# Causal mask on the diagonal tiles: two short TensorE products per head instead of a VectorE product

## The chip, the cores and the metric

The kernel runs on all 8 cores of one Trainium2 chip. Each core has its own part of the batch (2 of 16 sequences) and no core waits for another. The metric is the device time of the slowest core in microseconds.

## The reference

One transformer layer in float32, for x of shape (16, 2048, 1024), 16 heads of 64:

```python
x = x + _L0_attn_ref(_layernorm(x), Wq, Wk, Wv, Wo, gamma, beta)
x = x + _L0_ffn_ref(_layernorm(x), w_gate, w_up, w_down)

# inside _L0_attn_ref
scores = jnp.einsum('bhse,bhte->bhst', q, k)
causal = jnp.tril(jnp.ones((S, S), dtype=bool))
scores = jnp.where(causal, scores / jnp.sqrt(jnp.float32(E)), jnp.float32(-jnp.inf))
attn = jax.nn.softmax(scores, axis=-1)
out = jnp.einsum('bhst,bhte->bhse', attn, v)
# then y = x + heads @ Wo, and a second layernorm with gamma and beta;
# the FFN is silu(x @ wg.T) * (x @ wu.T) @ wd.T with int32 weights times 1/127
```

## The kernel before

Each core works on its two sequences as eight chunks of 512 queries; chunks 0 to 3 are the first sequence, 4 to 7 the second. Chunk g has `ntiles(g)` = 4, 8, 12 or 16 tiles of 128 keys. The attention phase runs over all chunks, in a chunk over 8 pairs of heads, in a pair over the tiles `tau`; one (chunk, pair, tile) is a step, and there are 640 steps. The last four tiles of every pair lie on the diagonal. There the columns that no query needs are left out, so that a diagonal step is 512, 384, 256 or 128 columns wide, and only its first 128 columns need a mask. That makes 8 chunks x 8 pairs x 4 = 256 diagonal steps.

The work of a step:

- `scores(step)` on TensorE (L517): two products, one for each head of the pair, with 64 rows of contraction each. They stand in the two row halves of the array (`tile_position=(64 * h, 0)`) and run side by side. The result, keys by queries, goes to one of two PSUM pairs, `spair`. Then the semaphore `sc` counts.
- On ScalarE (L931): one exponential over both heads into one of four buffers `pb`; it waits for `sc`, and for `av` where `pb` is still in use, and counts `ex`.
- On VectorE (L806), on diagonal steps alone: `pb[:, :, 0:128]` is multiplied by the triangle `mask`, for both heads in one instruction; it waits for `ex` and counts `mk`.
- `values(t)` on TensorE (L537): four products with 32 output rows each, in the four column quarters of the array, that run side by side; they wait for `ex`, and on diagonal steps for `mk`. Where a pair begins (`tau == 0`) they also wait for `anc`, the copy of the last pair's result out of bank `p4` by VectorE (L788). `sums(t)` (L550) adds up the denominators for two steps.

The order on each engine is fixed. TensorE's program goes by duos of two steps: scores(2m), scores(2m+1), then a portion of other work, then values(2m-2), values(2m-1), sums(2m-2). The portion comes from the hand-written table `SLOTS`: projections `q`, `k`, `v`, the output projection `w` (all L439), transposes `t` (L500), normalisations `b` (L481). Their results are taken out of the banks `p6` and `p7` by ScalarE (L892, L900) or VectorE (L655 to L701). VectorE's program follows the same duos: first the copy of a finished pair's result, then the masks of the duo's steps 2m-2 and 2m-1, then what the duo's portion ended, with the layer norms of earlier chunks among it. VectorE takes its instructions strictly in that order.

The feed-forward phase follows: for each of 8 chunks 24 gate and 24 up products of eight matmuls (L580, L586), and 8 down products of 24 matmuls (L601).

The constants stand in one table `cb`, sent by two GpSimd DMAs: columns 0 to 359 (triangle, identity, ones) ahead of all weights, and columns 360 to 1383 (`esel`, the selection matrices of `b`) behind the weights of q, k and v.

Of the kernel before, what the change touches and what calls it, by code (L numbers as in the profile page):

```python
# [8 lines left out]
F32 = mybir.dt.float32  # L9
BF16 = mybir.dt.bfloat16  # L10
# [3 lines left out]
ALU = AluOpType  # L14
# [11 lines left out]
NPB = 4  # L26
# [66 lines left out]
TAIL_ACT = {5: "f0", 8: "g0 f1", 11: "g1 f2", 14: "g2 f3", 17: "g3"}  # L93

SEMS = """d_cf d_gb d_cb d_ce d_xin d_xr0 d_xr1 d_xr2 d_x1s0 d_x1s1 d_x1s2 d_z2s d_wo d_zi0 d_zi1
d_wd0 d_wd1 d_wd2 d_xf0 d_xf1 d_xf2 d_o0 d_o1 d_o2 ex sc av mk anc sfo sln inv fmm fed fea sq bnd st1
rln r1 zd st3 r3 xb xbv vs vx st2 r2 z2d tev gmm umm silu hm dmm oadd""".split()
Sems = namedtuple("Sems", SEMS)

# [26 lines left out]
NSTEP = first_step(NCH)  # L126
NDUO = NSTEP // 2
TILE_OF = [(g, pr, tau) for g in range(NCH) for pr in range(8) for tau in range(ntiles(g))]
# [62 lines left out]
def kent(seq, c, p):  # L191

    if seq == 0:
        return c * 8 + p
    return ((0, 1, 8, 9, 16, 17, 24, 25), (2, 3, 4, 5, 6, 7, 10, 11),
            (12, 13, 14, 15, 18, 19, 20, 21), (22, 23, 26, 27, 28, 29, 30, 31))[c][p]
# [36 lines left out]
def build_program():  # L233
# [7 lines left out]
    dwu = nc.dram_tensor("wu", [NHC, 128, D], I32, kind="ExternalInput")  # L241
    dwd = nc.dram_tensor("wd", [NHC, 128, D], I32, kind="ExternalInput")
    dgb = nc.dram_tensor("gb", [128, 2 * D], F32, kind="ExternalInput")
    dcb = nc.dram_tensor("cb", [128, 1384], F32, kind="ExternalInput")
    dcf = nc.dram_tensor("cf", [128, 138], F32, kind="ExternalInput")
    dx1 = nc.dram_tensor("x1", [2 * SEQ, D], F32, kind="Internal")
    dz2 = nc.dram_tensor("z2", [2 * SEQ, D], BF16, kind="Internal")
# [4 lines left out]
    def at(name, shape, dtype, offset):  # L252
        return nc.alloc_sbuf_tensor_at(name, shape, dtype, offset=base + offset)
# [9 lines left out]
    qb = at("qb", [128, QRING, 512], BF16, 139264)  # L263
# [9 lines left out]
    inv = at("inv", [128, 512], BF16, 210944)  # L273
    sqb = at("sqb", [128, 5, 512], BF16, 211968)

    cb = at("cb_s", [128, 1384], BF16, 217088)
    cf = at("cf_s", [128, 138], F32, 219872)
    small = at("small", [128, 118], F32, 220448)

# [15 lines left out]
    sg = [at("sg%d" % i, [128, 512], F32, 211968 + 2048 * i) for i in range(2)]  # L295
    zi = [at("zi%d" % i, [128, D], BF16, 172032 + 2048 * i) for i in range(2)]

    mask = cb[:, 0:128]
    ident = cb[:, 128:256]
    heads32 = cb[:, 256:288]  # L300
    head_a = cf[:, 134:138]
    head_b = cf[:, 0:4]
    neg16 = cf[:, 4:132]
# [17 lines left out]
    def onesw(pr):  # L321
        return cb[:, 295 - pr:327 - pr]

    def esel(pr):
        return cb[:, 360 + 128 * pr:488 + 128 * pr]

    def qent(g, p):
        return (8 * g + p) % QRING
# [35 lines left out]
    with ExitStack() as stack:  # L364
# [52 lines left out]
        def _(pe):  # L417
# [27 lines left out]
            def fill(g, kind, i, lo, hi):  # L445
                if not here(g, kind, i):
                    return
                f = GROUP_NO[g, kind, i]
                if lo == 0 and f > 2:
                    emptied(f - 2)  # L450
                bank = fbank[f % 2]
                if kind in ("q", "k"):
                    w = wq if kind == "q" else wk
                    if lo == 0 and g <= 0 and chunk_of(g, kind, i) == 0:
                        pe.wait_ge(d_w[i + (8 if kind == "k" else 0)], 16)
                    if lo == 0 and (kind, i) == ("q", 0):
                        all_emptied(GROUP_NO[g, "t", 3])
                    project(lambda dc: w[:, i, dc, :], lambda dc: zt[:, dc, :], lo, hi, bank)
                elif kind == "v":
                    half, t = divmod(i, 4)  # L460
                    if lo == 0 and g <= 0 and chunk_of(g, kind, i) == 0:
                        for j in range(4):
                            pe.wait_ge(d_w[16 + 4 * half + j], 16)
                    project(lambda dc: zt[:, dc, 128 * t:128 * t + 128],
                            lambda dc: wv[:, half, dc, :], lo, hi, bank)
                elif kind == "w":
                    t, half = divmod(i, 2)
                    if lo == 0 and i == 0:
                        all_emptied(GROUP_NO[g, "b", 7])
                        if g == 1:  # L470
                            pe.wait_ge(S.d_wo, 128)
                    project(lambda p: an[:, aent(g - 1, p), 128 * t:128 * t + 128],
                            lambda p: wo[:, p, 512 * half:512 * half + 512], lo, hi, bank)
                elif kind == "b":
                    if i == 0:
                        pe.wait_ge(S.inv, g)
                        if g == 1:
                            pe.wait_ge(S.d_ce, 16)
                    for j in range(4):
                        r = slice(32 * j, 32 * j + 32)  # L480
                        last = pe.matmul(bank[r, :], esel(i)[:, r], inv[:], start=True, stop=True,  # L481
                                         tile_position=(0, 32 * j), skip_group_check=True)
                    last.then_inc(S.fmm, 1)
                elif kind in ("nq", "nk"):
                    first = 4 * norm_no(chunk_of(g, kind, i), kind, i)
                    pe.wait_ge(S.sq, first + 4)
                    for j in range(4):
                        last = pe.matmul(bank[32 * j:32 * j + 32, :], heads32, sqb[:, (first + j) % 5, :], start=True,
                                         stop=True, tile_position=(0, 32 * j), skip_group_check=True)
                    last.then_inc(S.fmm, 1)  # L490
                elif kind == "s":
                    pe.wait_ge(S.vs, n("vs", 4 if chunk_of(g, kind, i) % 4 else 3))
                    pe.matmul(bank[:, 0:8], neg16, bexp[:, 8 * i:8 * i + 8], start=True,
                              stop=True).then_inc(S.fmm, 1)
                elif kind == "t":
                    if lo == 0:
                        pe.wait_ge(S.zd, 4 * (g + 1) + i + 1)
                    tb = bank[:].bitcast(BF16)
                    for dc in range(2 * lo, 2 * hi):
                        last = pe.transpose(tb[:, 128 * dc:128 * dc + 128],  # L500
                                            zb[:, i, 128 * dc:128 * dc + 128], ident)
                    if hi == 4:
                        last.then_inc(S.fmm, 1)

            def scores(step):
                g, pr, tau = TILE_OF[step]
                w, off = width(g, tau)
                if step == first_step(g):
                    all_emptied(GROUP_NO[g - 1, "v", 3])
                elif (pr, tau) == (4, 0):  # L510
                    all_emptied(GROUP_NO[g, "s", 1])
                if step >= 2:
                    pe.wait_ge(S.ex, step - 1)
                ke, qe, c = kent(g // 4, tau // 4, pr), qent(g, pr), 128 * (tau % 4)
                for h in range(2):
                    r = slice(64 * h, 64 * h + 64)
                    last = pe.matmul(spair[step % 2][:, h, 0:w], kb[r, ke, c:c + 128],  # L517
                                     qb[r, qe, off:off + w], start=True, stop=True,
                                     tile_position=(64 * h, 0), skip_group_check=True)
                last.then_inc(S.sc, 1)  # L520

            def values(t):
                g, pr, tau = TILE_OF[t]
                w, off = width(g, tau)
                pe.wait_ge(S.ex, t + 1)
                if tau >= 4 * (g % 4):
                    pe.wait_ge(S.mk, n("mk"))
                if (pr, tau) == (4, 4 * (g % 4)):
                    all_emptied(GROUP_NO[g, "v", 7])
                if tau == 0 and t > 0:  # L530
# [76 lines left out]
        def _(v):  # L607
# [170 lines left out]
            z_of(0, 3)  # L778
            for kind, i in ended(-1, 0):
                after(-1, kind, i)  # L780
            v.wait_ge(S.d_cb, 16)
            for m in range(NDUO + 2):
                if m >= 2:
                    t = 2 * m - 3
                    g, pr, tau = TILE_OF[t]
                    if tau == ntiles(g) - 1:
                        v.wait_ge(S.av, t + 1)
                        v.tensor_copy(an[:, aent(g, pr), :], p4[:]).then_inc(S.anc, 1)  # L788
                        if pr == 7:
# [7 lines left out]
                            v.tensor_tensor(total[0:64, lo:512], p5[0:64, lo:512], odd[0:64, lo:512],  # L797
                                            ALU.add).then_inc(S.sfo, 1)
                            n("sfo")
                for t in (2 * m - 2, 2 * m - 1):  # L800
                    if 0 <= t < NSTEP:
                        g, pr, tau = TILE_OF[t]
                        if tau >= 4 * (g % 4):
                            v.wait_ge(S.ex, t + 1)
                            p = pb[t % NPB][:, :, 0:128]
                            v.tensor_tensor(p, p, mask.unsqueeze(1).broadcast_to([128, 2, 128]),  # L806
                                            ALU.mult).then_inc(S.mk, 1)
                if m < NDUO:
                    g = TILE_OF[2 * m][0]
                    for kind, i in ended(g, m - first_step(g) // 2):  # L810
# [140 lines left out]

        @block.gpsimd
        def _(g_):
            g_.dma_start(cb[:, 0:360], dcb[:, 0:360]).then_inc(S.d_cb, 16)

            def heads_of(w, i):
                return w[:, i, :, :].rearrange("p a b -> p (a b)")
# [2 lines left out]
            for half in range(2):  # L960
# [4 lines left out]
                for i in range(4):  # L965
                    g_.dma_start(wv[:, half, 2 * i:2 * i + 2, :].rearrange("p a b -> p (a b)"),
                                 dwv[4 * half + i, :, :]).then_inc(d_w[16 + 4 * half + i], 16)
            g_.dma_start(cb[:, 360:1384], dcb[:, 360:1384]).then_inc(S.d_ce, 16)
            for i in range(8):
                g_.dma_start(wo[:, i, :], dwo[i, :, :]).then_inc(S.d_wo, 16)  # L970

# [137 lines left out]
def _host_inputs(inputs):  # L1109
# [23 lines left out]
    m["wu"] = by_hidden(inputs["L0_ffn_w_up"])  # L1133
    m["wd"] = np.ascontiguousarray(np.asarray(inputs["L0_ffn_w_down"]).T.reshape(NHC, 128, D))

    cbv = np.zeros((128, 1384), dtype=np.float32)
    cbv[:, 0:128] = np.triu(np.ones((128, 128), dtype=np.float32))
    cbv[:, 128:256] = np.eye(128, dtype=np.float32)
    cbv[0:64, 256:272] = 1.0
    cbv[64:128, 272:288] = 1.0  # L1140
    cbv[:, 295] = 1.0
    cbv[:, 303:360] = 1.0
    for pr in range(8):
        cbv[pr, 360 + 128 * pr:424 + 128 * pr] = 1.0
        cbv[32 + pr, 424 + 128 * pr:488 + 128 * pr] = 1.0
    m["cb"] = cbv
    cfv = np.zeros((128, 138), dtype=np.float32)
    for j in range(4):
# [25 lines left out]
```

## Time and profile before

| | |
|---|---|
| time, median of 3 runs | 2019.79 us (2016.82 to 2020.14) |
| time of the profiled execution | 2018.68 us |
| its span on the slowest core, first to last instruction | 2017.1 us |
| spans of the 8 cores | 2010.6 to 2017.1 us |
| busy: TensorE, VectorE, ScalarE | 1905.1, 811.7, 870.7 us |
| attention phase (first to last product of the steps) | about 61 to 998 us |
| feed-forward phase | about 998 to 2017 us |

In a timeline row the first number is the start, the second how long the group lasts from its first start to its last end, x4 is the number of instructions in it, and the bracket tells how long the engine had stood idle and what ended that. A matmul's duration includes its way through the array, so the next one starts long before it ends; the pace of TensorE is read from starts. PEld is the load of the stationary operand.

### The profile page before, as it was taken

Reading aid. Unit: us, or ns where it says so; the run is one execution under the profiler, and the core shown is the slowest. Engines: PE = TensorE matmul, PEld = TensorE weight load, DVE = VectorE, ACT = ScalarE, POOL = GpSimd, SP = SyncE. Lnnn points to the kernel's source line nnn. Section 1 sums busy time; section 2 is a strip of 40 time slices with the busy share of each in tenths; the row PEclk is TensorE's granted clock in tenths of the full one; section 3 lists DMA queues with packets and bytes.
Section 4 is the critical chain, followed back from the end, with each engine's and each line's share of the span. In section 5 each row is a group of like instructions: output and inputs, shape, how many; then the busy total and the mean of one; then the engine's idle time right before and its main releaser. Section 6 shows DMA issues by size and latency. Waiting matters only on the chain.

```text
span 2017.1 us, 47627 instructions; the slowest of 8 cores (2010.6 to 2017.1 us)
## 1 busy us (share of the span) xinstructions
PE 1905.1 (94%) x18592; PEld 838.2 (42%) x18592; DVE 811.7 (40%) x1443; ACT 870.7 (43%) x1249; POOL 78.9 (4%) x134
## 2 busy tenths in 40 slices
PE   4899999999988999998799999999999999999999
PEld 2444343333433344433244444444444444444444
DVE  3345648547574765734664122121221222212121
ACT  2587787888647777788732010110101101011010
POOL 3000000000000000102100000000000000000000
PEclk9999999999989999999999999999999999999999
DMA  9712404114141320466845302103020020201101
GB/s 195 129 34 51 131 25 122 57 33 122 49 128 64 106 76 23 130 114 114 188 93 116 99 1 68 37 6 100 1 83 23 16 89 6 79 22 32 63 0 53
DMA packets 65447, 145.05 MB, mean 72 GB/s; under 512 B 7248, under 2 KB 23888, under 8 KB 65232
## 3 DMA queue, kind: packets, MB, share of 16 engines
q1 hardware_dynamic: 46512, 101.80, 15.4%
q0 software_dynamic: 18720, 40.21, 12.2%
q8 instruction: 156, 2.56, 0.5%
q14 instruction: 59, 0.48, 0.1%
HBM read 115.07 MB, written 41.94 MB: 78 GB/s over the span
## 4 chain that ended last, share of the span: by engine, by line
PE 79%; ACT 6%; issue 6%; DVE 5%; DMA 3%; POOL 0%; ACTq 0%; DVEq 0%; SPq 0%; POOLq 0%
PE p L439 17%; PE s L580 17%; PE p L601 16%; PE s L586 16%; PE s L517 6%; ACT pb L931 5%; PE p L537 4%; PE p L550 2%; DMA wv_s<-wv 2%; DVE small L612 1%; DMA xr<-bet 1%; DVE yb L678 1%; PE p L481 1%; ACT vb L900 1%; PE p L500 1%
## 5 line engine op out<-in xcount | busy, mean ns | idle before, releaser
L931 ACT ACTIVATE pb<-s,small 128x1024 bf16<-128x1024 f32 (+3 forms) x640 | 592.8, 985 | 134.1 <-PE s L517 131.9
L943 ACT ACTIVATE sg<-s 128x512 f32<-128x512 f32 x192 | 114.7, 597 | 832.5 <-PE s L580 832.5
L580 PE MATMUL s<-z2t,fw 128*128 128x512 bf16 x1536 | 364.2, 380 | 0.0
L586 PE MATMUL s<-z2t,fw 128*128 128x512 bf16 x1536 | 362.8, 379 | 0.0
L601 PE MATMUL p<-fw,hb 128*128 128x512 bf16 x1536 | 332.8, 379 | 0.0
L832 DVE TENSOR_TENSOR hb<-sg,s 128x512 bf16<-128x512 f32 x192 | 132.2, 688 | 490.7 <-PE s L586 474.6
L517 PE MATMUL s<-qb,kb 64*128 64x512 bf16 (+3 forms) x1280 | 195.5, 353 | 38.4 <-ACT pb L931 32.0
L580 PEld LDWEIGHTS s<-z2t,fw 128*128 128x128 bf16 x1536 | 150.0, 98 | 183.2 <-issue 4.5
L586 PEld LDWEIGHTS s<-z2t,fw 128*128 128x128 bf16 x1536 | 150.3, 98 | 181.2
L601 PEld LDWEIGHTS p<-fw,hb 128*128 128x128 bf16 x1536 | 150.3, 98 | 181.2
L537 PE MATMUL p<-pb,vb 128*32 128x512 bf16 (+3 forms) x2560 | 177.7, 351 | 18.7 <-DVE pb L806 12.9
L846 DVE SCALAR_TENSOR_TENSOR xr<-p,xr 128x512 f32<-128x512 f32 x64 | 44.3, 692 | 271.2 <-PE p L601 271.2
L439 PE MATMUL p<-wv_s,zt 128*32 128x512 bf16 x2048 | 128.3, 385 | 14.3 <-DMA wv_s<-wv 7.3
L439 PE MATMUL p<-zt,wk_s 128*32 128x512 bf16 x2048 | 130.4, 389 | 4.4 <-ACT kb L900 1.9
L517 PEld LDWEIGHTS s<-qb,kb 64*128 64x128 bf16 x1280 | 55.2, 93 | 185.5 <-issue 180.3
L439 PE MATMUL p<-zt,wq_s 128*32 128x512 bf16 x2048 | 128.7, 392 | 3.2 <-DVE zt L661 3.2
L439 PE MATMUL p<-wo_s,an 128*32 128x512 bf16 x2048 | 126.0, 380 | 2.5 <-DVE zt L661 1.5
L550 PE MATMUL p<-pb,cb_s 128*32 128x512 bf16 (+3 forms) x1280 | 119.3, 350 | 0.8 <-DVE an L797 0.8
L537 PEld LDWEIGHTS p<-pb,vb 128*32 128x32 bf16 x2560 | 71.0, 96 | 92.7 <-issue 38.6
L439 PEld LDWEIGHTS p<-wv_s,zt 128*32 128x32 bf16 x2048 | 50.2, 97 | 70.4 <-issue 32.5
L439 PEld LDWEIGHTS p<-zt,wk_s 128*32 128x32 bf16 x2048 | 51.7, 98 | 66.9 <-issue 30.6
L806 DVE TENSOR_TENSOR pb<-pb,cb_s 128x256 bf16<-128x256 bf16 x256 | 65.8, 285 | 33.9 <-ACT pb L931 31.7
(67 smaller groups left out, 1109.2 us busy)
## 6 DMA issues: line engine op xcount, KB each, us to landing
xr<-x SPq DMA_DIRECT2D x67, 512.0 KB, 4.5
x<-xr SPq DMA_DIRECT2D x32, 512.0 KB, 2.9
o<-xr SPq DMA_DIRECT2D x32, 512.0 KB, 2.7
xin<-x SPq DMA_DIRECT2D x29, 512.0 KB, 3.7
xr<-bet POOLq DMA_DIRECT2D x24, 512.0 KB, 4.7
z<-z2b SPq DMA_DIRECT2D x32, 256.0 KB, 2.5
zi<-z SPq DMA_DIRECT2D x128, 64.0 KB, 3.5
fw<-wg POOLq DMA_DIRECT2D x24, 256.0 KB, 15.9
```

What stands on the lines that cost most here:

```text
L439: last = pe.matmul(bank[r, :], w_of(dc)[:, r], rhs_of(dc), start=(dc == 0), stop=(dc == 7), tile_position=(0, 32 * j), skip_group_check=True)
L517: last = pe.matmul(spair[step % 2][:, h, 0:w], kb[r, ke, c:c + 128], qb[r, qe, off:off + w], start=True, stop=True, tile_position=(64 * h, ...
L537: pe.matmul(p4[r, off:off + w], vb[:, ve, hc:hc + 32], pb[t % NPB][:, j // 2, 0:w], start=(tau == 0), stop=end, tile_position=(0, 32 * j), ...
L550: last = pe.matmul(p5[32 * j:32 * j + 32, off:off + w], onesw(pr), pb[(t + k) % NPB][:, h, 0:w], start=(pr == 0 and tau == 0), stop=(pr == ...
L580: last = pe.matmul(gbank[hc % 2], wg[hc][:, 128 * dc:128 * dc + 128], z2t[c % 2][:, dc, :], start=(dc == 0), stop=(dc == 7))
L586: last = pe.matmul(ubank[hc % 2], wu[hc][:, 128 * dc:128 * dc + 128], z2t[c % 2][:, dc, :], start=(dc == 0), stop=(dc == 7))
L601: last = pe.matmul(dbank[j % 2][:], hb[hc][:, 128 * t:128 * t + 128], wd[hc][:, 512 * half:512 * half + 512], start=(hc == 0), stop=(hc == ...
L806: v.tensor_tensor(p, p, mask.unsqueeze(1).broadcast_to([128, 2, 128]), ALU.mult).then_inc(S.mk, 1)
L832: v.tensor_tensor(hb[hc][:], sg[hc % 2][:], ubank[hc % 2], ALU.mult).then_inc(S.hm, 1)
L846: v.scalar_tensor_tensor(y, dbank[j % 2][:], 1.0 / (127.0 * 127.0), y, ALU.mult, ALU.add).then_inc(S.oadd, 1)
L931: a.activation(pb[step % NPB][:, :, 0:w], spair[step % 2][:, :, 0:w], ACT.Exp, bias=bias[g % 2][:, pr:pr + 1], scale=0.125).then_inc(S.ex, 1)
L943: a.activation(sg[hc % 2][:], gbank[hc % 2], ACT.Silu, scale=1.0 / 127.0).then_inc(S.silu, 1)
```

## The change

On a diagonal step `scores` is no longer complete after its two products. Behind them stand four more, into the same banks and adding to what is there: for each half of the masked 128 columns (`part`), and for each head, one product with 64 rows of contraction and 64 columns. The stationary operand `later_keys[part]` has 64 rows and 128 columns of 0 and 1, the moving operand `far` is a 64 by 64 lower triangle of -32768. A key that lies behind its query gets a sum of at least one -32768 added to its score, and its exponential is 0. The VectorE product, its semaphore `mk` and the wait of `values` on it are gone. `esel` is stored in 32 columns for each selection rather than in 128, and `cb` shrinks from 1384 to 1064 columns, of which the first DMA now brings 552 instead of 360.

```diff
-        dcb = nc.dram_tensor("cb", [128, 1384], F32, kind="ExternalInput")
+        dcb = nc.dram_tensor("cb", [128, 1064], F32, kind="ExternalInput")
...
-    mask = cb[:, 0:128]
+    far = cb[:, 360:424]
+    later_keys = [cb[:, 0:128], cb[:, 424:552]]
...
-                        last = pe.matmul(bank[r, :], esel(i)[:, r], inv[:], start=True, stop=True,
+                        last = pe.matmul(bank[r, :], esel(i + 8 * (j // 2)), inv[:], start=True, stop=True,
...
+                diagonal = tau >= 4 * (g % 4)
                 for h in range(2):
                     r = slice(64 * h, 64 * h + 64)
                     last = pe.matmul(spair[step % 2][:, h, 0:w], kb[r, ke, c:c + 128],
-                                     qb[r, qe, off:off + w], start=True, stop=True,
+                                     qb[r, qe, off:off + w], start=True, stop=not diagonal,
                                      tile_position=(64 * h, 0), skip_group_check=True)
+                for part in range(2 if diagonal else 0):
+                    for h in range(2):
+                        r = slice(64 * h, 64 * h + 64)
+                        last = pe.matmul(spair[step % 2][:, h, 64 * part:64 * part + 64], later_keys[part][r, :],
+                                         far[r, :], start=False, stop=True, tile_position=(64 * h, 0),
+                                         skip_group_check=True)
                 last.then_inc(S.sc, 1)
...
                 pe.wait_ge(S.ex, t + 1)
-                if tau >= 4 * (g % 4):
-                    pe.wait_ge(S.mk, n("mk"))
...
-                for t in (2 * m - 2, 2 * m - 1):
-                    if 0 <= t < NSTEP:
-                        g, pr, tau = TILE_OF[t]
-                        if tau >= 4 * (g % 4):
-                            v.wait_ge(S.ex, t + 1)
-                            p = pb[t % NPB][:, :, 0:128]
-                            v.tensor_tensor(p, p, mask.unsqueeze(1).broadcast_to([128, 2, 128]),
-                                            ALU.mult).then_inc(S.mk, 1)
...
-            g_.dma_start(cb[:, 0:360], dcb[:, 0:360]).then_inc(S.d_cb, 16)
+            g_.dma_start(cb[:, 0:552], dcb[:, 0:552]).then_inc(S.d_cb, 16)
...
-            g_.dma_start(cb[:, 360:1384], dcb[:, 360:1384]).then_inc(S.d_ce, 16)
+            g_.dma_start(cb[:, 552:1064], dcb[:, 552:1064]).then_inc(S.d_ce, 16)
```

TensorE's program at the beginning of the attention phase, before: `s` is the PSUM pair, each row of scores is one step's two products, and the words in brackets are the semaphores that the instruction waits for.

```order
L517 MATMUL s<-qb,kb 128x256 [waits ex]
L517 MATMUL s<-qb,kb 128x256
L517 MATMUL s<-qb,kb 128x128 [waits ex]
L517 MATMUL s<-qb,kb 128x128
L439 MATMUL p<-zt,wq_s 32x512 [waits fea,d_w7]
L439 MATMUL p<-zt,wq_s 32x512 x31
L439 MATMUL p<-zt,wk_s 32x512 [waits fea,d_w12]
L439 MATMUL p<-zt,wk_s 32x512 x31
L537 MATMUL p<-pb_61,vb 32x512 [waits ex,mk]
L537 MATMUL p<-pb_61,vb 32x512 x3
```

The same place now; the lines have moved by a few numbers (scores are L520, the new products L526, values L544).

```order
L520 MATMUL s<-qb,kb 128x256 [waits ex]
L520 MATMUL s<-qb,kb 128x256
L526 MATMUL s<-cb_s 128x64 x4
L520 MATMUL s<-qb,kb 128x128 [waits ex]
L520 MATMUL s<-qb,kb 128x128
L526 MATMUL s<-cb_s 128x64 x4
L441 MATMUL p<-zt,wq_s 32x512 [waits fea,d_w7]
L441 MATMUL p<-zt,wq_s 32x512 x31
L441 MATMUL p<-zt,wk_s 32x512 [waits fea,d_w12]
L441 MATMUL p<-zt,wk_s 32x512 x31
L544 MATMUL p<-pb_61,vb 32x512 [waits ex]
L544 MATMUL p<-pb_61,vb 32x512 x3
```

Every diagonal step has gained four products directly behind its own two and ahead of everything else, and the values no longer wait for `mk`. VectorE's program in the first pairs, before:

```order
L806 TENSOR_TENSOR pb_63<-pb_63,cb_s 128x2x128 [waits ex]
L806 TENSOR_TENSOR pb_64<-pb_64,cb_s 128x2x128 [waits ex]
L685 TENSOR_REDUCE small<-p 128x1 [waits fmm]
L788 CAST an<-p 128x512 [waits av]
L806 TENSOR_TENSOR pb_61<-pb_61,cb_s 128x2x128 [waits ex]
L806 TENSOR_TENSOR pb_62<-pb_62,cb_s 128x2x128 [waits ex]
L612 BN_STATS small<-xin 128x6 [waits d_xin,st1]
```

And now:

```order
L692 TENSOR_REDUCE small<-p 128x1 [waits fmm]
L794 CAST an<-p 128x512 [waits av]
L619 BN_STATS small<-xin 128x6 [waits d_xin,st1]
L619 BN_STATS small<-xin 128x6
L626 BN_AGGR small<-small 128x2 [waits bnd]
```

The pairs of masks between the other instructions are gone, and with them their waits for `ex`; the rest stands in the same order.

## Rows read from the trace of the kernel before

**Rows 1.** The page: the span, and the chain that ended last, by engine.

```profile
span 2017.1 us, 47627 instructions; the slowest of 8 cores (2010.6 to 2017.1 us)
...
PE 79%; ACT 6%; issue 6%; DVE 5%; DMA 3%; POOL 0%; ACTq 0%; DVEq 0%; SPq 0%; POOLq 0%
```

**Rows 2.** Stages chunk 4 and chunk 7: length, busy time (instructions) by engine, clock.

```profile
core 7: us, PE busy (x) PEld busy (x) DVE busy (x) ACT busy (x) POOL busy (x), PEclk, DMA share, GB/s
...
516.00:614.60 98.60, 82.94 (x1368) 38.37 (x1366) 64.11 (x128) 51.00 (x99) 3.96 (x4) 0.95 0.33 98
...
850.60:997.80 147.20, 124.19 (x1718) 47.72 (x1718) 73.56 (x129) 127.27 (x146) 26.52 (x51) 1.00 0.73 135
```

**Rows 3.** Waits, 61 to 1000 us: total us, times, longest.

```profile
ACT pb L931 <- PE s L517: 131.9, 187, 2.8
...
PE s L517 <- ACT pb L931: 32.0, 79, 0.9
...
PE p L537 <- DVE pb L806: 12.9, 13, 2.6
PE p L537 <- DVE an L788: 5.3, 5, 2.2
...
PE p L439 <- DVE zt L661: 3.8, 3, 2.3
```

**Rows 4.** Groups by line and shape: the mask. Busy, mean ns, idle before.

```profile
L806 DVE TENSOR_TENSOR pb<-pb,cb_s 128x256 bf16<-128x256 bf16 x256 | 65.8, 285 | 33.9 <-ACT pb L931 31.7 <-issue 0.5
```

**Rows 5.** TensorE's timeline, 300 to 303 us, steps of 512 columns.

```profile
300.06 0.61 PE L517 MATMUL s<-qb,kb 64*128 64x512 bf16 x4
300.60 0.83 PE L439 MATMUL p<-zt,wq_s 128*32 128x512 bf16 x12
301.26 0.60 PE L537 MATMUL p<-pb,vb 128*32 128x512 bf16 x8
301.69 0.39 PE L550 MATMUL p<-pb,cb_s 128*32 128x512 bf16 x4
302.01 0.39 PE L517 MATMUL s<-qb,kb 64*128 64x512 bf16 x2
```

**Rows 6.** TensorE's timeline at 74 us (256 and 128 columns) and 556 us (transposes).

```profile
74.36 0.34 PE L517 MATMUL s<-qb,kb 64*128 64x256 bf16 x4
74.63 0.62 PE L439 MATMUL p<-zt,wk_s 128*32 128x512 bf16 x8
...
556.06 0.62 PE L500 MATMUL p<-cb_s,zb 128*128 128x128 bf16 x8
```

**Rows 7.** Line 517: loads of its stationary operand, ns min/median/max.

```profile
L517 PEld LDWEIGHTS s<-qb,kb x1280: 92/93/115, 61.0 to 994.5; 64*128 64x128 bf16 x183
```

**Rows 8.** TensorE's waits in chunks 3, 4 and 7, in that order.

```profile
PE s L517 <- ACT pb L931: 5.6, 16, 0.5
...
PE p L537 <- DVE pb L806: 5.8, 3, 2.6
...
PE s L517 <- ACT pb L931: 16.8, 39, 0.6
...
PE p L537 <- DVE pb L806: 3.5, 4, 1.7
```

**Rows 9.** Timeline in chunk 4: a pair begins on a diagonal step.

```profile
572.09 0.67 DVE L788 CAST an<-p 128x512 bf16<-128x512 f32 x1
...
572.67 0.48 DVE L806 TENSOR_TENSOR pb<-pb,cb_s 128x256 bf16<-128x256 bf16 x2
...
573.42 0.63 PE L537 MATMUL p<-pb,vb 128*32 128x512 bf16 x8 [2.02 <-DVE pb L806]
```

**Rows 10.** Timeline at the end of the attention phase.

```profile
995.11 0.39 PE L550 MATMUL p<-pb,cb_s 128*32 128x512 bf16 x4
...
996.72 0.49 DVE L806 TENSOR_TENSOR pb<-pb,cb_s 128x256 bf16<-128x256 bf16 x2
...
997.15 0.53 PE L537 MATMUL p<-pb,vb 128*32 128x256 bf16 x8 [1.65 <-DVE pb L806]
```

**Rows 11.** The stretches behind these two waits, columns as in rows 2.

```profile
573.80:577.20 3.40, 3.40 (x35) 0.92 (x28) 3.27 (x8) 2.38 (x5) 0.00 (x0) 0.50 0.53 136
...
997.10:1000.50 3.40, 3.35 (x19) 1.34 (x20) 2.17 (x4) 0.17 (x1) 2.02 (x4) 0.50 0.71 190
```

**Rows 12.** DMA issues: the first part of the constants, KB, us to landing.

```profile
cb_s<-cb POOLq DMA_DIRECT2D x1, 90.0 KB, 6.3
```

More of the change, by code:

```diff
@@ L95 @@
 SEMS = """d_cf d_gb d_cb d_ce d_xin d_xr0 d_xr1 d_xr2 d_x1s0 d_x1s1 d_x1s2 d_z2s d_wo d_zi0 d_zi1
-d_wd0 d_wd1 d_wd2 d_xf0 d_xf1 d_xf2 d_o0 d_o1 d_o2 ex sc av mk anc sfo sln inv fmm fed fea sq bnd st1
+d_wd0 d_wd1 d_wd2 d_xf0 d_xf1 d_xf2 d_o0 d_o1 d_o2 ex sc av anc sfo sln inv fmm fed fea sq bnd st1
 rln r1 zd st3 r3 xb xbv vs vx st2 r2 z2d tev gmm umm silu hm dmm oadd""".split()
@@ L274, in build_program @@
     sqb = at("sqb", [128, 5, 512], BF16, 211968)
-    cb = at("cb_s", [128, 1384], BF16, 217088)
+    cb = at("cb_s", [128, 1064], BF16, 217088)
     cf = at("cf_s", [128, 138], F32, 219872)
@@ L322, in onesw, with esel @@
         return cb[:, 295 - pr:327 - pr]
-    def esel(pr):
-        return cb[:, 360 + 128 * pr:488 + 128 * pr]
+    def esel(row):
+        return cb[:, 552 + 32 * row:584 + 32 * row]
     def qent(g, p):
@@ L780, in _ @@
                 after(-1, kind, i)
-            v.wait_ge(S.d_cb, 16)
             for m in range(NDUO + 2):
@@ L1134, in _host_inputs @@
     m["wd"] = np.ascontiguousarray(np.asarray(inputs["L0_ffn_w_down"]).T.reshape(NHC, 128, D))
-    cbv = np.zeros((128, 1384), dtype=np.float32)
-    cbv[:, 0:128] = np.triu(np.ones((128, 128), dtype=np.float32))
+    cbv = np.zeros((128, 1064), dtype=np.float32)
+    after = np.tril(np.ones((64, 64), dtype=np.float32), -1).T
+    for r in (0, 64):
+        cbv[r:r + 64, 0:64] = after
+        cbv[r:r + 64, 64:128] = 1.0
+        cbv[r:r + 64, 488:552] = after
+        cbv[r:r + 64, 360:424] = -32768.0 * np.tril(np.ones((64, 64), dtype=np.float32))
     cbv[:, 128:256] = np.eye(128, dtype=np.float32)
@@ L1143, in _host_inputs @@
     for pr in range(8):
-        cbv[pr, 360 + 128 * pr:424 + 128 * pr] = 1.0
-        cbv[32 + pr, 424 + 128 * pr:488 + 128 * pr] = 1.0
+        cbv[pr, 552 + 32 * pr:584 + 32 * pr] = 1.0
+        cbv[32 + pr, 808 + 32 * pr:840 + 32 * pr] = 1.0
     m["cb"] = cbv
```

## The prediction

> **What bounds the kernel now.** I read the page first. Its chain of work that ended last runs for 79% through TensorE and for 5% through VectorE [rows 1], so TensorE's time is nearly the kernel's time, and an edit counts by what it adds to TensorE's program or takes from its waits. Only the attention phase, 61 to 998 us, is touched. There I took the busy time by stage: chunk 4 lasts 98.6 us with TensorE busy 82.94, chunk 7 lasts 147.2 us with ScalarE busy 127.27 [rows 2]. So ScalarE is close to being the bound in the last chunk of a sequence, and far from it in the first. Then the waits say who is short. ScalarE waits 131.9 us for scores, TensorE only 32.0 us for exponentials [rows 3]: mostly TensorE is late and ScalarE stands ready. Of these 32.0 us, 16.8 lie in chunk 7 and 5.6 in chunk 3 [rows 8]. For the masks TensorE waits 12.9 us in 13 places, for other VectorE work 5.3 us (copies of `an`) and 3.8 us (copies of `zt`) [rows 3].
>
> **What is removed.** 256 VectorE products of 285 ns, 65.8 us busy in sum [rows 4]. VectorE is not the bound, so their length is worth nothing by itself; what counts is the wait behind them. The profile counts a wait only from the end of the previous product. A 512-column product lasts 0.39 us while its successor follows after 0.216 [rows 5], so each wait really costs about 0.17 us more: 12.9 + 13 x 0.17 = 15 us. Not all of it goes:
>
> - Three waits, 5.8 us, are in chunk 4 [rows 8]. The timeline of one shows that two things come late one behind the other: the copy of `an` runs to 572.76, the two masks to 573.15, the values start at 573.42 [rows 9]. They need the copy too, since the pair begins there. Without masks they start about 0.48 us earlier, not 2.02. Three times 0.48 gives 1.4 us.
> - The other ten make 7.1 us, with their hidden parts 8.8. In chunks 3 and 7, where TensorE also waits for ScalarE, half of what is won is waited away again: I subtract 1.5 us. The last wait of the phase, 1.65 us behind the masks at 996.72 [rows 10], is not among those: no exponential follows, so it is won in full. Left are 7.3 us.
> - With the masks gone, the VectorE work behind them is done up to 0.48 us (a pair) earlier. TensorE waits for such work in about 14 places, 12 us in all, of which rows 3 show the two largest. I take 2.5 us; the bounds are 0 and 14 x 0.48 = 6.7.
> - Behind the long waits TensorE's granted clock was 0.50, that is 1.2 of 2.4 GHz, for 3.4 us [rows 11]. Each such stretch costs half of itself, 1.7 us. If the wait at the end of the phase goes, that one probably goes with it; those in chunk 4 follow a wait that stays at about 1.5 us, so I count little for them. Together 2 us, bounds 0 and 6.8 (four stretches).
>
> Sum of what is saved: 1.4 + 7.3 + 2.5 + 2 = 13.2 us.
>
> **What is added.** 256 times four loads of 64x128 and four products of 64 columns. The two heads stand in different row halves and run side by side, as the scores do: the four 512-column products of two steps take from 300.06 to 300.60 [rows 5]. So a diagonal step gets two short pairs, one behind the other, 512 in all. What does a pair take?
>
> - Below: by the columns. The two 512-column groups of values start 0.43/2 = 0.216 us apart [rows 5], that is 0.42 ns for each column, so 64 columns are 27 ns, and with a fixed part of 2.5 ns (0.216 - 512 x 0.417 ns) 29.6 ns. That holds if the load is hidden behind the product before.
> - Above: by the nearest row with short products that each need a new stationary operand. Eight transposes of 128 columns take 0.62 us to the end of the last, whose own share is its columns and the 0.17 us through the array, 0.22: 0.40/7 = 57 ns each [rows 6]. That is what 128 columns take, so the load costs nothing there, and a pair of half the columns can't take more unless half-array loads are slower.
> - In between: the first score product of a duo has its load unhidden. The two steps and the change of array shape behind them take 0.54 us from 300.06, and 0.27 us for 256 and 128 columns [rows 5, 6]. A change of shape costs 0.10 us over the columns (301.69 to 302.01 is 0.32 against 0.216) [rows 5]. So 0.54 is 0.216 x 2 + 0.10 + 0.01, and 0.27 is 0.11 + 0.055 + 0.10 + 0.01: an unhidden load adds only some 10 ns. With that a short pair takes 39 ns.
>
> I take 34 ns, between the two values that the row for loads of this very shape supports: 512 x 34 = 17.4 us. The array's shape stays 64x128 from the scores to the short products, so the 0.10 us for a change are paid as often as before.
>
> Part of it lies in the waits for ScalarE. Each chunk gets 2.2 us more. In chunk 7 TensorE has 16.8 us of such waits and swallows all 2.2; in chunk 3 (5.6 us) I take 1.3; in the four chunks that share most of the remaining 9.6 us together 2.2; in chunks 0 and 4 nothing. That is 5.7, and 11.7 us stay on the path. The semaphore `sc` also counts some 60 ns later, but on the second step of a duo ScalarE is still busy with the first, and on the first it is the same delay that is counted already.
>
> **The constants.** The first DMA grows from 90 KB [rows 12] to 138. It shares the queues with the first rows of x, of which the first products wait. At 90 KB in 6.3 us, with x beside it, I count 0.3 us, at most 3. The selection matrices and the smaller second DMA cost nothing: the products are the same number and size.
>
> **Sum.** 11.7 + 0.3 - 13.2 = -1.2 us. The profiled execution took 2018.68 us, 1.1 below the median of the three; so 2017.5 on its scale and 2018.6 on the median's. I predict **2019 us**, no difference that can be told: a measurement of this kernel tells about 0.2%, 4 us.
>
> **The rivals.**
>
> - *Faster: VectorE's backlog was the true cost* (chance 0.28). Pairs at 29.6 ns give 15.2 us, less 5.3 swallowed, 9.9 with the 0.3 of the constants 10.2. Saved: 8.8 + 1.4 in full, 5 for earlier VectorE work, and 5.1 for three stretches at the low clock, 20.3. Result -10, so 2010 us. For it: chunk 4 shows VectorE late in a row [rows 9] and low clock behind it [rows 11]. Against it: what is late there is mainly the copy and the layer norms ahead of it, and they stay.
> - *Slower: the short pairs take as long as the transposes*, 57 ns (0.18): 512 x 57 = 29.2 us, of which the waits swallow 8. 21.2 + 0.3 - 13.2 = +8.3, so 2028 us. It decides from about 45 ns for a pair, where the sum passes +4 us. For it: it is the only row of short products with a load each. Against: there it is the columns that take the 57 ns.
> - *Slower: the loads are not hidden behind so short a product*, and a pair takes as long as its load, 93 ns [rows 7] (0.05): 47.6 us, 11 swallowed, so +23.7 and 2043 us. Against it: the transposes load 128 columns each too, and keep a pace of 57 ns. "TensorE: Matmul & The Clock Gate" of the Trainium skill, section on LDWEIGHTS, gives the time of a load as its columns over 1.2 GHz whatever the rows, which would be 107 ns here; its estimate by 107 ns would be 55 us before anything is swallowed. The trace has 93 ns for the length and shows a faster pace, so I give this little.
> - *The wait moves* (0.07): the values then wait for the copy of `an` or for a late bank instead of the mask nearly everywhere, and only 4 us are saved. 12.0 - 4 = +8, so 2028 us. Against it: outside chunks 0 and 4 no diagonal step begins a pair.
>
> **How the numbers follow.** My forecast has 0.42. Its own range is 2014 to 2025 us; of the 0.42 I give 0.05 to faster, 0.04 to slower. With the faster rival 0.33 faster; with the three slower ones 0.34 slower; 0.33 within 0.2%. The range that holds 8 in 10 reaches from the faster rival to the two at 2028 and a little past them: 2009 to 2033.
>
> **What would show it.** Right: the new products come in pairs 30 to 40 ns apart; two diagonal steps and the change of shape take 0.13 to 0.15 us more than before; no wait for a mask is left; in chunk 4 the values at a pair's beginning wait some 1.5 us for the copy of `an`; TensorE's waits for exponentials in chunk 7 shrink by about 2 us; the last values of the phase follow at once and the clock stays at 1.0 behind them. Wrong, if pairs are 57 ns or more apart, if chunk 4 loses much more than 1.4 us of waits, or if waits for evacuations by VectorE or ScalarE appear that were not there.

## The result, and the profile after

The changed kernel takes 2021.66 us (median of 20 runs) against 2018.76 us for the kernel before, measured beside it: the ratio is 1.0019, with a 95% interval of 1.0011 to 1.0026. It is slower by 3.8 us (2.2 to 5.2). The medians are over all executions, but the ratios, and every difference in us worked out from one, are over the fast ones alone: in some executions of any kernel here cores of one die run at a lower clock and take longer, as cores 4 and 5 did in the profiled execution of `twice`, whose rows are therefore of core 0. I had forecast 2019 us, 1.2 us less than before, and no difference that can be told. The forecast that nothing much happens was close in size and wrong in its sign, and the interval excludes it.

The page of the changed kernel, its span and its chain by engine, against [rows 1]:

```profile
span 2020.5 us, 48905 instructions; the slowest of 8 cores (2011.4 to 2020.5 us)
...
PE 81%; ACT 6%; issue 6%; DVE 3%; DMA 3%; POOL 0%; ACTq 0%; DVEq 0%; SPq 0%; POOLq 0%
```

VectorE has lost two hundredths of the chain and TensorE has gained two. The waits from 61 to 1000 us, against [rows 3]:

```profile
ACT pb L929 <- PE s L520: 75.6, 111, 2.9
ACT pb L929 <- PE s L526: 60.5, 78, 2.8
PE s L520 <- ACT pb L929: 33.0, 81, 1.9
PE p L544 <- DVE an L794: 11.3, 8, 2.4
...
PE p L441 <- DVE zt L668: 4.1, 3, 2.6
PE s L526 <- issue: 1.3, 1, 1.3
```

The waits for masks, 12.9 us, are gone. But the waits for the copy of `an` (L794) have risen from 5.3 to 11.3 us (on the other seven cores to 9.2), those for exponentials from 32.0 to 33.0, and those for `zt` from 3.8 to 4.1. ScalarE's wait for scores, 131.9 us before, is 136.1, and now 60.5 of it are waits for the last short product (L526). The last row is one of several waits of TensorE for which the profile shows no cause ("issue"). Added up and taken as the mean of the eight cores, these have risen from 1.1 to 3.4 us; without the short products (`gain_only`, next section) they are 1.1 again.

TensorE's timeline at two diagonal steps (512 and 384 columns):

```profile
73.49 0.39 PE L520 MATMUL s<-qb,kb 64*128 64x512 bf16 x2
73.72 0.22 PE L526 MATMUL s<-cb_s 64*128 64x64 bf16 x4
73.78 0.33 PE L520 MATMUL s<-qb,kb 64*128 64x384 bf16 x2
73.94 0.22 PE L526 MATMUL s<-cb_s 64*128 64x64 bf16 x4
74.09 0.40 PE L490 MATMUL p<-sqb,cb_s 128*32 128x512 bf16 x4
```

Four short products take from 73.72 to 73.78. The single records give the starts 73.718, 73.746 and 73.775 us: a pair every 28.5 ns, so 57 ns a step and 14.6 us for all 256. The loads are hidden behind 64 columns. From 73.94 to the change of shape at 74.09 it is 0.15 us, of which 0.12 follow the start of the second pair.

Chunk 4 against [rows 9] (a pair begins on a diagonal step):

```profile
574.84 0.66 DVE L794 CAST an<-p 128x512 bf16<-128x512 f32 x1
...
575.65 0.56 PE L544 MATMUL p<-pb,vb 128*32 128x512 bf16 x8 [1.40 <-DVE an L794]
```

The values start behind the copy and have waited 1.40 us, as predicted for this place (1.5). The end of the attention phase, against [rows 10], and the clock behind it, against [rows 11]:

```profile
1000.54 0.38 PE L557 MATMUL p<-pb,cb_s 128*32 128x512 bf16 x4
...
1000.71 0.52 PE L544 MATMUL p<-pb,vb 128*32 128x256 bf16 x8
```

```profile
1001.30:1004.70 3.40, 3.40 (x18) 1.45 (x16) 2.79 (x4) 0.21 (x2) 2.78 (x6) 1.00 0.09 5
```

The last values follow at once, and the clock behind them is 1.00 where it was 0.50.

**Where the time went.** I took the start of the first score product of each chunk on all eight cores and the mean of the eight, in us. The feed-forward row goes from its first product to its last. The last two columns are of gain_only, a kernel of the next section.

| stage | before | after | difference | gain_only | difference |
|---|---|---|---|---|---|
| up to chunk 0 | 61.6 | 61.6 | 0.0 | 62.1 | +0.5 |
| chunk 0 | 64.1 | 66.5 | +2.4 | 63.3 | -0.8 |
| chunk 1 | 107.9 | 107.0 | -1.0 | 106.7 | -1.2 |
| chunk 2 | 128.6 | 129.5 | +1.0 | 128.7 | +0.2 |
| chunk 3 | 152.6 | 152.8 | +0.2 | 151.5 | -1.1 |
| chunk 4 | 96.5 | 95.4 | -1.2 | 93.9 | -2.6 |
| chunk 5 | 109.8 | 109.8 | 0.0 | 108.0 | -1.8 |
| chunk 6 | 125.5 | 126.7 | +1.2 | 125.5 | 0.0 |
| chunk 7 | 147.7 | 147.5 | -0.2 | 145.0 | -2.7 |
| feed-forward | 1015.0 | 1015.0 | 0.0 | 1014.9 | -0.1 |

The feed-forward phase is untouched. Chunk 0 pays most. It has 32 diagonal steps like every chunk, so 1.8 us of short products, but TensorE waited there neither for masks nor for exponentials, so that nothing was won or hidden. And a short product at 78 us stands for no reason that the profile shows (the 1.3 us of "issue" above; on every core there is such a wait at this place, 0.2 to 1.3 us). The sum, +2.4 us, lies below the 3.8 of the runs but inside what eight cores of one execution tell.

### The profile page after: what moved, and what is told of

Same layout as the page of the kernel before. It is cut to its first block, busy times and chain, and to the rows that moved or that the text cites. A ratio compares the mean times of both kernels' runs of the same rounds, so it can differ in the third digit from the quotient of the medians.

```text
span 2020.5 us, 48905 instructions; the slowest of 8 cores (2011.4 to 2020.5 us)
## 1 busy us (share of the span) xinstructions
PE 1912.4 (95%) x19616; PEld 866.6 (43%) x19616; DVE 754.4 (37%) x1187; ACT 870.9 (43%) x1249; POOL 78.9 (4%) x134
## 3 DMA queue, kind: packets, MB, share of 16 engines
q0 software_dynamic: 18720, 40.13, 12.3%
## 4 chain that ended last, share of the span: by engine, by line
PE 81%; ACT 6%; issue 6%; DVE 3%; DMA 3%; POOL 0%; ACTq 0%; DVEq 0%; SPq 0%; POOLq 0%
PE p L441 18%; PE p L608 16%; PE s L587 16%; PE s L593 16%; PE s L520 6%; ACT pb L929 5%; PE p L544 4%; PE p L557 2%; DMA wv_s<-wv 1%; DMA xr<-bet 1%; DVE small L619 1%; PE p L483 1%; PE s L526 1%; DVE yb L685 1%; PE p L502 0%
## 5 line engine op out<-in xcount | busy, mean ns | idle before, releaser
L929 ACT ACTIVATE pb<-s,small 128x1024 bf16<-128x1024 f32 (+3 forms) x640 | 592.9, 984 | 138.3 <-PE s L520 75.6
L520 PE MATMUL s<-qb,kb 64*128 64x512 bf16 (+3 forms) x1280 | 200.5, 352 | 40.9 <-ACT pb L929 33.0
L544 PE MATMUL p<-pb,vb 128*32 128x512 bf16 (+3 forms) x2560 | 175.4, 348 | 11.5 <-DVE an L794 11.3
L441 PE MATMUL p<-wv_s,zt 128*32 128x512 bf16 x2048 | 130.1, 389 | 12.3 <-DMA wv_s<-wv 7.2
L520 PEld LDWEIGHTS s<-qb,kb 64*128 64x128 bf16 x1280 | 61.5, 93 | 182.0 <-issue 177.0
L441 PE MATMUL p<-wo_s,an 128*32 128x512 bf16 x2048 | 127.6, 383 | 3.0 <-DVE zt L668 1.5
L544 PEld LDWEIGHTS p<-pb,vb 128*32 128x32 bf16 x2560 | 68.9, 96 | 76.6 <-issue 21.6
L441 PEld LDWEIGHTS p<-zt,wq_s 128*32 128x32 bf16 x2048 | 50.5, 98 | 62.4 <-issue 22.4
```

The lines of the kernel that those rows point to most:

```text
L441: last = pe.matmul(bank[r, :], w_of(dc)[:, r], rhs_of(dc), start=(dc == 0), stop=(dc == 7), tile_position=(0, 32 * j), skip_group_check=True)
L544: pe.matmul(p4[r, off:off + w], vb[:, ve, hc:hc + 32], pb[t % NPB][:, j // 2, 0:w], start=(tau == 0), stop=end, tile_position=(0, 32 * j), ...
L929: a.activation(pb[step % NPB][:, :, 0:w], spair[step % 2][:, :, 0:w], ACT.Exp, bias=bias[g % 2][:, pr:pr + 1], scale=0.125).then_inc(S.ex, 1)
```

## The experiments

**cost_only** is the kernel before with the short products added and VectorE's masks kept.

```diff
 # the changed kernel, with the masks back
+                if tau >= 4 * (g % 4):
+                    pe.wait_ge(S.mk, n("mk"))
...
+                            v.tensor_tensor(p, p, mask.unsqueeze(1).broadcast_to([128, 2, 128]),
+                                            ALU.mult).then_inc(S.mk, 1)
```

> The kernel before with the short products added on all 256 diagonal steps, and VectorE's masks and their wait kept (the short products and the masks do the same thing twice; the constants grow by one table). It measures the added part alone. Theory A (nothing is swallowed: where a short product comes late, ScalarE itself is waiting for it, so the delay passes on): 512 pairs at 28.5 ns, 14.6 us more than before, about 1.8 us in every chunk, chunks 3 and 7 too, and TensorE's waits for exponentials stay at 32 us or more. Theory B (the prediction's: waits for ScalarE swallow 5.7 us, all of it in chunk 7 and most of it in chunk 3): 9 us more than before, nothing in chunk 7, and waits for exponentials of some 27 us.

2026.59 us against 2019.36, ratio 1.0027 (1.0010 to 1.0043): 5.5 us more (2.0 to 8.7). That is neither theory (the interval excludes both 9 and 14.6 us), and nearer to B. The waits, on core 0:

```profile
PE s L529 <- ACT pb L949: 29.6, 75, 1.0
PE p L555 <- DVE pb L824: 9.9, 12, 2.5
PE p L555 <- DVE an L806: 5.3, 5, 2.2
```

Those for exponentials fell by 2.4 us, and those for masks by 3.0: later products find the mask ready more often. Chunk 7 is 1.1 us longer, so B's place is wrong; chunk 4 is 1.3 us shorter, and its time at the low clock fell from 7.2 to 3.8 us (**The clock**, below).

**gain_only** takes the short products out of the changed kernel, so nothing masks inside the diagonal tiles.

```diff
-                for part in range(2 if diagonal else 0):
+                for part in range(0):
```

> The changed kernel without the short products: nothing masks the diagonal tiles, so the output lacks the causal mask inside them. It measures what taking the masks off VectorE saves by itself. Theory A (waits at values were all that was to be had, and part of them turned into waits for the copy of an): 11 to 12 us less than before. Theory B (the prediction's sum of 13.2 us, with earlier VectorE work and the clock in it): 13 us less or more. If the two single effects of cost_only and gain_only add up to the 2.4 to 3.8 us of the whole change, they don't act on each other.

2010.78 us, ratio 0.9952 (0.9933 to 0.9971): 9.7 us less (5.9 to 13.5). The interval holds both theories; in the traces the attention phase is 10.1 us shorter (mean of eight cores), less than either. The waits, on core 1:

```profile
PE s L520 <- ACT pb L929: 36.0, 85, 1.8
PE p L544 <- DVE an L794: 10.5, 7, 2.4
PE s L520 <- ACT vb L898: 6.9, 7, 1.9
PE p L441 <- DVE zt L668: 4.1, 3, 2.6
```

So the masks' 12.9 us turn into 5.2 us for the copy, 4.0 for exponentials and 1.9 for ScalarE's copies of `vb` (5.0 before): 11.1 us of wait come back elsewhere (by the means of eight cores, 9.9 of 13.4).

The kernels can be compared more closely than by waits. Apart from the short products TensorE's program has the same 13270 matmuls from the first score to the feed-forward phase, so the time from each one's start to the next can be set side by side. This counts delays that are too short for the view of waits as well. I took first, at each place, only the cores that are not at the low clock there. By this, gain_only gains 14.1 us in front of values (net of the longer waits for the copy) and loses 6.5 in front of scores and 0.4 elsewhere: 7.2 us are left. The low clock makes up the other 2.9 of the 10.1.

The two single effects, +5.5 and -9.7, don't add up to +3.8; the short products cost 13.5 us beside no masks (0.0067 of the ratio) and 5.5 beside masks. In the traces it is 12.5 and 6.3.

**twice** issues the short products two times.

```diff
-                for part in range(2 if diagonal else 0):
+                for part in (0, 1, 0, 1) if diagonal else ():
```

> The changed kernel with the short products issued twice (the sum below is then at least two times -32768, with the same result): 1024 pairs instead of 512. Theory A: another 14.6 us over the changed kernel, so some 18 us over before, by equal parts of 1.8 us a chunk. Theory B: the more TensorE has to do, the less it waits for ScalarE; chunks 3 and 7 take the second set for nothing too, some 9 us over the changed kernel.

Ratio 1.0056 (1.0035 to 1.0078): 11.3 us over before, 7.5 over the changed kernel. Theory A's 14.6 is refuted for the second set, and B's 9 is met in size. B's place is met in half: on the cores other than 4 and 5 chunk 7 is no longer than in the changed kernel, but chunk 3 is 1.2 us longer. Core 0 of twice:

```profile
PE s L520 <- ACT pb L929: 30.6, 73, 1.9
PE p L544 <- DVE an L794: 8.9, 8, 2.4
PE s L520 <- ACT vb L898: 5.3, 6, 1.9
```

The same core of the changed kernel:

```profile
PE s L520 <- ACT pb L929: 32.9, 81, 1.9
PE p L544 <- DVE an L794: 9.2, 7, 2.4
PE s L520 <- ACT vb L898: 6.8, 7, 1.8
```

The waits for exponentials fell by 2.3 us, those for the copy by 0.3 and those for `vb` by 1.5: 4.1 us are swallowed, nearly all of it by waits for ScalarE. The first set had taken 2.5 out of the waits for exponentials (35.4 to 32.9, means of eight cores) and nothing out of those for the copy.

**only_3_and_7** puts the short products back into gain_only in the two chunks where I had let them be swallowed.

```diff
-                diagonal = tau >= 4 * (g % 4)
+                diagonal = tau >= 4 * (g % 4) and g in (3, 7)
```

> gain_only (no masks anywhere, so the output lacks the causal mask inside the diagonal tiles) with the short products put back in chunks 3 and 7 alone, where the prediction let the waits for ScalarE swallow 3.5 us of them. 64 steps of 57 ns are 3.6 us. Theory A (the waits lie on the steps off the diagonal, and behind the diagonal ones ScalarE waits for TensorE, so the delay passes on): chunks 3 and 7 are 1.3 and 2.5 us longer than in gain_only, as between gain_only and the changed kernel, and the rest is as in gain_only, some 6 to 7 us under before. Theory B (swallowed): both chunks as long as in gain_only within 0.3 us.

2012.45 us, ratio 0.9970 (0.9958 to 0.9982), 6.1 us under before. Against gain_only chunk 3 is 1.3 us longer and chunk 7 1.0, of 1.8 nominal each, and the waits for exponentials go from 36.0 to 34.8:

```profile
PE s L520 <- ACT pb L929: 34.8, 83, 1.8
ACT pb L929 <- PE s L526: 9.5, 20, 1.3
```

1.3 us of 3.6 are swallowed where I had 3.5. The second row says why: at 20 of these 64 steps ScalarE itself stood and waited for the short product.

**first_steps and second_steps** split cost_only by the place in the duo: `tau % 2 == 0` or `tau % 2 == 1` for the short products.

> cost_only with the short products on the first step of each duo alone (diagonal steps of 512 and 256 columns), 128 steps, VectorE's masks kept everywhere. Theory A: the exponential of a duo's first step is the one that ScalarE waits for, so the delay holds up ScalarE as well as TensorE: more than half of cost_only's 5.5 to 7 us, some 4 to 5. Rival: TensorE's time alone counts, each half costs half, 3 us.

> The same on the second step of each duo alone (384 and 128 columns). ScalarE is busy with the first step's exponential when these products run. Theory A: less than half of cost_only, 1 to 3 us. Rival: half, 3 us.

Ratios 1.0028 (1.0018 to 1.0038) and 1.0026 (1.0017 to 1.0036): 5.7 and 5.2 us. The place in the duo makes no difference that can be told, so theory A is not borne out. In the changed kernel ScalarE does wait for the short products on first steps alone (33.6 and 26.3 us, against 0 and 0.5):

```profile
L929 ACT ACTIVATE pb<-s,small 128x1024 bf16<-128x1024 f32 x448 | 474.7, 1112 | 111.2 <-PE s L520 75.6 <-PE s L526 33.6 <-issue 0.3
...
L929 ACT ACTIVATE pb<-s,small 128x768 bf16<-128x768 f32 x64 | 57.4, 897 | 0.0
L929 ACT ACTIVATE pb<-s,small 128x512 bf16<-128x512 f32 x64 | 44.0, 688 | 26.6 <-PE s L526 26.3
L929 ACT ACTIVATE pb<-s,small 128x256 bf16<-128x256 f32 x64 | 30.1, 470 | 0.5 <-PE s L526 0.5
```

But a delay on a second step costs as much in the end. By the runs half of the products cost as much as all of them in cost_only. The traces have 4.5 and 4.8 us for the halves and 6.3 for the whole; matmul by matmul, outside the low clock, it is 5.4, 5.4 and 8.9. So the clock separates the halves from the whole by some 2 us.

**The clock.** This is one more reading of the same traces. The record of the granted clock gives for each core the stretches at 1.2 GHz; summed from 75 to 1010 us, mean of eight cores: before 20.1 us, after 13.2, gain_only 11.5, cost_only 13.2, first_steps 15.4, second_steps 19.2, hybrid 11.9. At most half of that is time lost: 10 us before, 6.6 after. In [rows 11] such a stretch followed a wait of 1.65 and of 2.02 us. What a stretch costs can be read in chunk 2 of the kernel before, where four cores have one of 3.4 us and take 128.9 to 129.2 us, and three have none and take 127.5 to 127.6: 1.5 us, a little under half. So the changed kernel wins at most 3.4 us by clock, gain_only 4.3, cost_only 3.4. Matmul by matmul it is less, 1.8, 2.9 and 2.6.

That cost_only wins it too, with most mask waits kept, is one reason why the products are cheaper there: added to gain_only they give none of it back, they lose 0.9 to 1.1. That makes some 4 us of the 8 (6.2 in the traces) by which the two prices differ. The rest is what the products hide beside masks: outside the low clock they cost 8.9 us there and 11.4 without masks. All this is read from traces of one execution each; no run varied the clock alone, and why the stretches went in cost_only stays open.

**hybrid** has short products on 16 duos (32 steps) where TensorE had waited for a mask, and VectorE's masks on the other 224.

```diff
+SHORT = {(1, 5, 3), (1, 7, 2), (2, 5, 5), (3, 4, 7), (3, 5, 6), (3, 6, 7), (4, 4, 0), (4, 5, 0),
+         (4, 7, 0), (5, 5, 3), (5, 7, 2), (6, 4, 5), (7, 4, 6), (7, 5, 6), (7, 5, 7), (7, 7, 7)}
...
+    return tau >= 4 * (g % 4) and ((g, pr, tau // 2) in SHORT)
```

> Short products only on the 16 duos (32 of 256 diagonal steps) where TensorE waited for a mask in the trace of before, VectorE's masks on the other 224. Theory A: 64 pairs cost 1.8 us, and the waits go as they went in the changed kernel, some 9 us, so about 7 us faster than before, 2012. Rival: taking a wait away at one place makes VectorE late at the next, a mask that now stays in the way; then the gain is below 3 us.

2016.19 us, ratio 0.9985 (0.9964 to 1.0006): probably 3 us faster, not certain. The waits:

```profile
PE s L533 <- ACT pb L953: 34.3, 83, 1.9
PE p L559 <- DVE an L810: 12.5, 10, 2.5
```

With an eighth of the products the waits for masks are down to 0.5 us. But the copy of `an` is waited for 12.5 us on this core (10.3 in the mean of eight), 6.4 of them in chunk 4.

**copy_act and hybrid_act** let ScalarE make the eight copies of chunk 4, on the kernel before and on the hybrid.

```diff
+                if m >= 2:
+                    g, pr, tau = TILE_OF[2 * m - 3]
+                    if g in COPY_ACT and tau == ntiles(g) - 1:
+                        a.wait_ge(S.av, 2 * m - 2)
+                        a.activation(an[:, aent(g, pr), :], p4[:], ACT.Copy).then_inc(S.anc, 1)
```

> The kernel before (all masks on VectorE) with one thing else: in chunk 4 the eight copies of a finished pair's result out of p4 are made by ScalarE instead of VectorE. The changed kernel turned chunk 4's waits for masks into waits for this copy. Theory A (the copy, late behind layer norms on VectorE, was the true cause there): the copies come in time, waits at values in chunk 4 fall from 6 to about 3 us (the masks still stand behind the layer norms), chunk 4 is 2 to 4 us shorter and so is the kernel. Rival (the masks are as late as the copy): nothing changes.

> The hybrid (short products on 16 duos, VectorE's masks on the rest) and chunk 4's copies on ScalarE. Theory A: in the three duos of chunk 4 now neither a mask nor a copy is late, and their waits at values of 4.9 us go: 3 to 5 us faster than the hybrid, some 2012 us. Rival (TensorE then waits for the next late thing of VectorE or for ScalarE): within 1 us of the hybrid.

copy_act: 2019.20 us against 2019.76, ratio 0.9995 (0.9975 to 1.0014), no difference; in chunk 4 two masks are still waited for:

```profile
PE p L540 <- DVE pb L810: 3.7, 2, 2.1
```

hybrid_act: 2012.70 us, ratio 0.9959 (0.9941 to 0.9977), 8.3 us faster than before and faster than both kernels. In chunk 4 VectorE's masks and copies have left the list:

```profile
PE p L457 <- ACT vb L926: 2.4, 2, 1.8
PE p L457 <- DVE zt L686: 2.3, 1, 2.3
PE p L562 <- ACT an L950: 2.0, 1, 2.0
```

Chunk 4 is 4.7 us shorter than before (hybrid 1.8, copy_act 2.3). Each cure alone leaves the other late thing in place.

**pool_mask and pool_act** move the masks to GpSimd; pool_act also has the copies of chunk 4 on ScalarE.

```diff
-                            v.tensor_tensor(p, p, mask.unsqueeze(1).broadcast_to([128, 2, 128]),
+                            g_.tensor_tensor(p, p, mask.unsqueeze(1).broadcast_to([128, 2, 128]),
```

> The kernel before with the 256 mask products on GpSimd, the same instruction at the same place of a duo, VectorE and TensorE without them. Tells whether the third place for the mask has neither price. Theory A: GpSimd has time, TensorE gets no more work, and the gain is that of gain_only, up to 10 us. Rival: a GpSimd product takes far longer than VectorE's 285 ns, or slows VectorE beside it, or stands behind a DMA that GpSimd has to issue and waits for; then values wait for masks more than the 12.9 us of before and the kernel is slower.

> The masks on GpSimd and chunk 4's copies on ScalarE. Theory A: 3 us faster than the masks on GpSimd alone, both effects on VectorE's backlog in chunk 4 being separate. Rival: the same as the masks on GpSimd alone.

Ratios 1.0051 (1.0026 to 1.0076) and 1.0058 (1.0040 to 1.0077), 10 to 12 us slower. The group and the wait:

```profile
L980 POOL TENSOR_TENSOR pb<-pb,cb_s 128x256 bf16<-128x256 bf16 x256 | 180.6, 736 | 604.3 <-ACT pb L923 598.0
```

```profile
PE p L537 <- POOL pb L980: 17.9, 16, 5.4
```

736 ns instead of 285 (the profile's spans on GpSimd are rough), and up to 5.4 us late. Chunks 3 and 7 of pool_mask are 6.2 and 7.7 us longer. In chunk 7 GpSimd also issues the DMAs of the feed-forward weights, some 0.55 us each; whether they are what makes a mask late there was not tested. pool_act is no faster than pool_mask, so its theory A fails, although its chunk 4 is 2.2 us shorter.

## Why the prediction was wrong

Ratios of the runs give the balance: saved 9.7 us (gain_only), added 13.5 us, net 3.8. I had 13.2 saved and 12.0 added, net -1.2. The interval of gain_only (5.9 to 13.5) is wide enough to hold my 13.2, but the traces of the eight cores say the same as the medians: 10.1 saved, 12.5 added.

**The step that failed is the sum of what is saved**, 3 to 3.5 us too high. In its terms I had 10.2 us won at values (1.4 and 8.8), 1.5 waited away again, 2.5 for earlier VectorE work and 2 for the clock. Matmul by matmul it is 14.1 won at values, 6.5 lost in front of scores and 0.4 elsewhere, and 2.9 for the clock. So the term that was sized wrong is what is waited away again, 1.5 where 6.9 came back; more won at values than I had covers a part of it. The same by the view of waits:

- "In chunks 3 and 7, where TensorE also waits for ScalarE, half of what is won is waited away again: I subtract 1.5 us." The view of waits shows 4.0 us come back as waits for exponentials, in chunks 1 and 2 too. It was wrong to ask which chunk is bound by ScalarE: TensorE that comes earlier meets the exponential in chunks 1 and 2 as well (0.7 and 1.0 us more of such waits, in chunk 3 1.1 and in chunk 7 0.5).
- "I take 2.5 us" for VectorE's later work being ready sooner. Waits for `zt` went from 3.8 to 4.1 us and for the copy from 5.3 to 10.5 (9.2 in the mean of eight cores), most of the rise in chunk 4. There was nothing to win. This was the rival "the wait moves", with 0.07, and half of it happened.
- Chunk 4 (1.4 us) and the end of the phase were right: 1.40 us of wait stay at the place shown, the waits at values in chunk 4 fell by 1.2 to 1.5 us (means of eight cores), and the last values don't wait.
- The clock I sized at 2 us; by the two readings above it gave 2.9 to 4.3 in gain_only and 1.8 to 3.4 in the change. So this term was right or too low, and the terms for the waits missed by more than the sum does.

**The added part** came out 0.5 to 1.5 us too low, with errors that nearly cancel; that it came so near is luck. The short pairs take 28.5 ns, not 34: 14.6 us instead of 17.4, a little under my lower bound of 29.6. The load is hidden wholly, as in the faster rival; the rivals with 57 and 93 ns are refuted. With the last goes the estimate of 55 us that took the pace from a load's time in the Trainium skill ("TensorE: Matmul & The Clock Gate", section on LDWEIGHTS), 107 ns for 128 columns: the trace records 94 ns for such a load and a pair every 28.5. But of the 14.6 us only 1 to 2 are gone in the balance (14.6 less 13.5, or 12.5 in the traces) where I had 5.7. Waits for ScalarE do swallow some 3.5 (those for exponentials fall from 35.4 to 32.9 us, those for `vb` by 1.1), but the waits for no shown cause grow by 2.3 and the clock loses 1. Both were missing from my sum. That "chunk 7 swallows all 2.2" because its waits sum up to 16.8 us is the same fault as above: only_3_and_7 shows 0.8 of 1.8 swallowed in chunk 7, since three quarters of those waits (12.3 of 16.7 us, mean of eight cores) lie on steps off the diagonal. The constants cost nothing that the mean start of chunk 0 shows (61.6 both).

Of the signs that I had named for the mechanism being right, one did not come: TensorE's waits for exponentials in chunk 7 were to shrink by about 2 us and went from 16.8 to 16.5 (the view of waits there has `PE s L520 <- ACT pb L929: 16.5, 39, 0.6`). Pairs were 28.5 ns apart, not 30 to 40, and the two steps with the change of shape take 0.11 us more rather than 0.13 to 0.15. Two signs of its being wrong did not occur (pairs of 57 ns, much less wait in chunk 4); the third, new waits for evacuations, came as longer ones: for the copy of `an` as above, and for `vb` in front of scores from 5.0 to 6.5 us.

## What to carry to other kernels

A wait that is removed is worth what the next wait in line leaves of it: before counting it, look at each place up for the second thing that is late there (here the copy, the exponential). Slack summed over a stage hides added work only in the duos where it lies; the work has to be put there. And moving a job wholly off an engine can cost more than it brings, where moving an eighth of it, at the places where it is waited for, brings a gain together with moving the copies that are late there.

## What the runs showed of the hardware

- A pair of half-array products of 64 columns with new 64x128 operands each runs every 28.5 ns; two loads recorded at 94 ns each are hidden behind it.
- The same product on 128x256 bf16 takes 285 ns on VectorE and, as the profile records it, 736 ns on GpSimd.
- With much the same work the stretches at 1.2 GHz between 75 and 1010 us summed up to 8 us a core in hybrid_act, 20 in the kernel before and 30 in pool_mask (means of eight cores). What that is worth between before and hybrid_act is 6 us if half of it is lost, and 4.4 matmul by matmul: half or more of what that version gains.
